# Negated row maxima put into spare rows of the query stack by DMA instead of a selection product

### What does this kernel compute?

```python
q, k = rms(x @ wq.T) * qn_w, rms(x @ wk.T) * kn_w      # per head of 16
s = (q @ k.T) * HD ** -0.5                             # 256 x 256 per head, causal mask
p = exp(s - rowmax(s)); o = (p @ v) / rowsum(p)
x = x + o @ wo.T
```

### Which lines change?

The key stack's rows 48 to 50 of each head hold 1.0, and the same rows of the transposed query stack `qT` receive the three parts of the negated maxima, so that the score product adds them. Two DMAs per sequence, issued by ScalarE after its copy of the transposed maxima, carry 24 rows each to three partitions of `qT` (one DMA for even heads, one for odd). The maxima are stored in the order (even or odd, part, head pair), and the four steps that split them become eight. `sel`, its making on GpSimd and the third product of each half of a score go. TensorE waits for the DMAs where it waited for the copy. `negT` moves into a reused buffer. The order lists are the same.

```diff
-        nstack, negT = sb("nstack", [P, 2, P], BF16), sb("negT", [P, SEQ], BF16)
-        npart = nstack[:, :, 0:3 * HEADS].rearrange("p q (h a) -> p q h a", h=HEADS)
+        nstack, negT = sb("nstack", [P, 2, P], BF16), in_T(SEQ // 2).bitcast(BF16)
+
+        npart = nstack[:, :, 0:3 * HEADS].rearrange("p q (r a m) -> p q a r m", r=2, a=3)
...
                         act.activation(negT[:, :], fb[2][:, 0:P].bitcast(BF16), ACT.Copy).then_inc(negT_ready.sem, 1)
+                        act.wait_ge(negT_ready.sem, negT_ready.at(t, b + 1))
+                        for r in range(2):
+                            act.dma_start(qT[r * 64 + 3 * HD:r * 64 + 3 * HD + 3, :, :],
+                                          negT[r * 3 * HEADS // 2:(r + 1) * 3 * HEADS // 2, :]
+                                          ).then_inc(neg_rows.sem, 16)
...
+                R.done(dve.memset(ks[:, :, 3 * HD:3 * HD + 3], 1.0))
...
-                            if n < 8:
-                                o, w = mx[:, 1, group(n)[0]:group(n)[-1] + 1:2], SEQ
-                            else:
-                                o, w = mx[:, 0, group(n)[0]:group(n)[-1] + 1:2], P
+                            first = n % 2 * (HEADS // 2) + group(n)[0] // 2
+                            w = SEQ if n < 8 else P
+                            o = mx[:, int(n < 8), first:first + TT // w]
...
-                        F.done(dve.tensor_scalar(npart[:, :, :, 0], mx[:, :, :], -1.0, None, ALU.mult))
+                        m_, r_ = (a[:, :, :].rearrange("p q (r m) -> p q r m", r=2) for a in (mx, mr))
+                        for q in range(2):
+                            F.done(dve.tensor_scalar(npart[:, q, 0, :, :], m_[:, q, :, :], -1.0, None, ALU.mult))
...
                     if h == 0:
-                        pe.wait_ge(negT_ready.sem, negT_ready.at(t, n // HEADS + 1))
+                        pe.wait_ge(neg_rows.sem, neg_rows.at(t, 32 * (n // HEADS + 1)))
...
-                        pe.matmul(bank[:, lo:lo + P], c.identb[:, :], c.mask[:, P:2 * P],
-                                  start=False, stop=False, skip_group_check=True)
-                        i = pe.matmul(bank[:, lo:lo + w], c.sel[:, h, :], negT[:, qs_:SEQ],
+                        i = pe.matmul(bank[:, lo:lo + P], c.identb[:, :], c.mask[:, P:2 * P],
                                       start=False, stop=True, skip_group_check=True)
```

More of the change, by code:

```diff
@@ L1099, in phase_bc @@
 def phase_bc(nc, c, out):
-    KF, KE, KR = 109, 17, TILES * SUB + 5 + 13 + 9 + 2 * sum(kind != "B" for kind, _ in FIRST_LOADS)
+    KF, KE, KR = 115, 17, TILES * SUB + 5 + 14 + 9 + 2 * sum(kind != "B" for kind, _ in FIRST_LOADS)
     PB = GROUP
@@ L1196, in phase_bc @@
         rsum = spare[:, 3 * TILES * SUB * 8:3 * TILES * SUB * 8 + 2 * TILES * SUB].rearrange("p (a s) -> p a s", a=2)
-        f_var, f_rstd, f_pool = count("f_var", 2), count("f_rstd", 2), count("f_pool", 5, 6)
+        f_var, f_rstd, f_pool = count("f_var", 2), count("f_rstd", 2), count("f_pool", 5, 3)
         b_var, b_rstd, b_pool = count("b_var", 1), count("b_rstd", 1), count("b_pool", 3)
@@ L1210, in phase_bc @@
         np_ready, negT_ps, negT_ready = count("np_ready", SEQS), count("negT_ps", SEQS, 4), count("negT_ready", SEQS, 4)
+        neg_rows = count("neg_rows", 32 * SEQS)
         P_ps, p_f, p_hi, pv_ps = (count(n, HEADS * SEQS) for n in ("P_ps", "p_f", "p_hi", "pv_ps"))
@@ L1503, in masks @@
                 pool.memset(c.mask[:, :], 0.0).then_inc(f_pool.sem, 1)
-                pool.memset(c.sel[:, :, :], 1.0).then_inc(f_pool.sem, 1)
-                pool.wait_ge(f_pool.sem, 2)
+                pool.wait_ge(f_pool.sem, 1)
                 pool.affine_select(out=c.mask[:, 0:P], in_=c.mask[:, 0:P], compare_op=ALU.is_ge, fill=-1e30, base=0,
@@ L1510, in masks @@
                                    base=0, pattern=[[1, P]], channel_multiplier=-1).then_inc(f_pool.sem, 1)
[L1512 to L1516, removed]
             run(pool, masks, {}, {}, lambda i, plan, before: {}, front, lambda t: {})
@@ L1939, in f @@
                         dve.wait_ge(mx_ready.sem, mx_ready.at(t, (b + 1) * 12))
-                        F.done(dve.tensor_scalar(npart[:, :, :, 0], mx[:, :, :], -1.0, None, ALU.mult))
+                        m_, r_ = (a[:, :, :].rearrange("p q (r m) -> p q r m", r=2) for a in (mx, mr))
+                        for q in range(2):
+                            F.done(dve.tensor_scalar(npart[:, q, 0, :, :], m_[:, q, :, :], -1.0, None, ALU.mult))
                         F.settle()
-                        F.done(dve.scalar_tensor_tensor(mr[:, :, :], mx[:, :, :], -1.0, npart[:, :, :, 0], ALU.mult,
-                                                        ALU.subtract))
+                        for q in range(2):
+                            F.done(dve.scalar_tensor_tensor(r_[:, q, :, :], m_[:, q, :, :], -1.0, npart[:, q, 0, :, :],
+                                                            ALU.mult, ALU.subtract))
                         F.settle()
-                        F.done(dve.tensor_copy(npart[:, :, :, 1], mr[:, :, :]))
+                        for q in range(2):
+                            F.done(dve.tensor_copy(npart[:, q, 1, :, :], r_[:, q, :, :]))
                         F.settle()
-                        dve.tensor_tensor(npart[:, :, :, 2], mr[:, :, :], npart[:, :, :, 1],
-                                          ALU.subtract).then_inc(np_ready.sem, 1)
+                        for q in range(2):
+                            i = dve.tensor_tensor(npart[:, q, 2, :, :], r_[:, q, :, :], npart[:, q, 1, :, :], ALU.subtract)
+                        i.then_inc(np_ready.sem, 1)
                     return f
@@ L2541, in program @@
         c.ident, c.identb = sb("ident", [P, P]), sb("identb", [P, P], BF16)
-        c.mask, c.sel = sb("mask", [P, 2 * P], BF16), sb("sel", [P, HEADS, P], BF16)
+        c.mask = sb("mask", [P, 2 * P], BF16)
         c.eps, c.scr = sb("eps", [P, 17]), sb("scr", [P, 5])
```

### What does the profiler show before the change?

One profiled execution on the slowest core, in us unless ns is written; L12 is line 12 of the kernel. 1 busy time (PEld: TensorE's weight loads), 2 busy tenths in 40 slices (PEclk: granted clock), 3 DMA queues, 4 the chain that ended last, 5 costly groups with the idle time before them and its releaser, 6 DMA issues.

```text
span 2782.1 us, 54669 instructions
## 1 busy us (share of the span) xinstructions
PE 2649.8 (95%) x21702; PEld 1822.9 (66%) x22016; DVE 1914.4 (69%) x4037; ACT 1849.0 (66%) x2877; POOL 367.0 (13%) x408
## 2 busy tenths in 40 slices
PE   3999979999999999999999999999999999999998
PEld 1666646666776677667766776677667766774665
DVE  5888855678767565766576657666666668668774
ACT  3777756656776676767676766676667666776744
POOL 4766530001010001000000001000100010011010
PEclk8999989999999999999999999999999999999999
DMA  2010135533342213221222222222222122211012
GB/s 70 24 32 27 51 120 209 182 135 133 116 148 76 84 67 105 76 93 66 98 91 86 77 81 90 93 69 81 97 88 82 66 84 84 77 62 31 28 34 78
DMA packets 59612, 235.86 MB, mean 85 GB/s; under 512 B 6696, under 2 KB 25184, under 8 KB 40800
## 3 DMA queue, kind: packets, MB, share of 16 engines
q1 hardware_dynamic: 57824, 228.14, 23.6%
q0 software_dynamic: 1536, 4.20, 0.5%
HBM read 200.57 MB, written 31.72 MB: 83 GB/s over the span
## 4 chain that ended last, share of the span: by engine, by line
PE 70%; ACT 7%; DVE 5%; issue 3%; POOL 1%; DMA 1%; DVEq 0%; SPq 0%; ACTq 0%
PE c_down L2432 20%; PE up L2417 19%; PE up L2164 12%; PE c_down L2489 4%; PE c_front L2173 2%; ACT L1679 2%; ACT g L1679 2%; PE c_front L2299 1%; PE c_front L2303 1%; PE c_front L2186 1%; ACT c_room L1568 1%; PE c_front L2276 1%; PE c_front L2258 1%; PE c_front L2164 1%; PE c_front L2301 1%
## 5 line engine op out<-in xcount | busy, mean ns | idle before, releaser
L2069 DVE TENSOR_TENSOR c_lo<-g,c_hi 128x512 bf16<-128x512 f32 x720 | 488.3, 695 | 263.8 <-ACT c_hi L1681 252.3
L1679 ACT ACTIVATE g<-up,b 128x512 f32<-128x512 f32 x508 | 347.8, 685 | 408.0 <-PE up L2417 390.5
L1681 ACT ACTIVATE c_hi<-g 128x512 bf16<-128x512 f32 x688 | 433.3, 630 | 24.6 <-PEq L139 2.7
L2432 PE MATMUL c_down<-ring,c_hi 128*128 128x256 bf16 x2048 | 352.5, 275 | 11.5 <-DVE c_lo L2069 6.6
L2417 PE MATMUL up<-xT,c_ring 128*128 128x512 bf16 x1437 | 349.7, 380 | 7.3 <-ACT g L1679 1.9
L2417 PE MATMUL up<-xT,ring 128*128 128x512 bf16 x1416 | 343.9, 380 | 9.2 <-ACT g L1679 4.0
L2432 PE MATMUL c_down<-c_ring,c_hi 128*128 128x256 bf16 x2048 | 347.3, 273 | 0.1
L2432 PE MATMUL c_down<-ring,c_lo 128*128 128x256 bf16 x1024 | 281.2, 275 | 0.0
L2432 PE MATMUL c_down<-c_ring,c_lo 128*128 128x256 bf16 x1024 | 279.1, 273 | 0.0
L2432 PEld LDWEIGHTS c_down<-ring,c_hi 128*128 128x128 bf16 x2048 | 198.6, 98 | 73.3 <-issue 10.3
L2417 PEld LDWEIGHTS up<-xT,c_ring 128*128 128x128 bf16 x1536 | 147.3, 98 | 141.1 <-ACT g L1679 3.7
(11 more groups left out here) (404 smaller groups left out, 5657.3 us busy)
## 6 DMA issues: line engine op xcount, KB each, us to landing
ring<-kept_dense SPq DMA_DIRECT2D x56, 1024.0 KB, 4.8
c_ring<-kept_dense SPq DMA_DIRECT2D x56, 1024.0 KB, 4.8
c_ring<-kept_experts SPq DMA_DIRECT2D x57, 512.0 KB, 3.3
room<-in_WB SPq DMA_DIRECT2D x16, 1024.0 KB, 6.9
c_ring<-kept_experts SPq DMA_DIRECT2D x23, 384.0 KB, 3.4
kept_dense<-ring SPq DMA_DIRECT2D x8, 1024.0 KB, 4.8
kept_dense<-c_ring SPq DMA_DIRECT2D x8, 1024.0 KB, 4.8
c_ring<-in_WC SPq DMA_DIRECT2D x9, 512.0 KB, 4.7
```

What stands on the lines that cost most here:

```text
L1679: act.activation(g[:, h % 4, :], ub[n % 2][:, :], ACT.Gelu, bias=bias).then_inc(g_ready.sem, 1)
L1681: act.activation(hi14[:, a, :], g[:, h % 4, :], ACT.Copy).then_inc(hi_ready.sem, 1)
L2069: dve.tensor_tensor(lo14[:, a, :], g[:, h % 4, :], hi14[:, a, :], ALU.subtract).then_inc(lo_ready.sem, 1)
L2432: m = pe.matmul(bank, (hi14, lo14)[xp][:, a, s * P:(s + 1) * P], r[:, wp, o + KC * P:o + CHUNK], start=(k == 0 and n == 0 and s % 2 == 0), ...
```

### How fast was the old version?

| | |
|---|---|
| median of 3 runs | 2784.06 us (2782.84 to 2784.78) |
| the profiled execution's own time | 2783.86 us |
| its span | 2782.1 us, 54669 instructions |
| TensorE products busy | 2649.8 us (95%), 21702 instructions |
| TensorE weight loads busy | 1822.9 us (66%) |
| VectorE busy | 1914.4 us (69%) |
| ScalarE busy | 1849.0 us (66%) |
| GpSimd busy | 367.0 us (13%) |
| chain of waits that ended last | TensorE 70%, ScalarE 7%, VectorE 5% |
| DMA | 235.86 MB, mean 85 GB/s |

### What happened to the run time?

Run time stayed within half a per cent, up by 0.41%.

The changed kernel takes 2793.21 us (median of 6 runs, 2792.2 to 2798.14) against 2783.25 us (6 runs of the kernel before). The ratio is 1.0041 with a 95% interval of 1.0029 to 1.0052: slower by about 10 us, with 42 us of product work on TensorE gone.

The account below looks back on a forecast made before the run. The prediction took TensorE to bound the kernel where the change acts. From 2784 us it took 40 us for products removed, added 26 us of stalls and 1 us, giving 2771 us, between 2758 and 2786.

Parts of the forecast that it names:

- the 1 us set for VectorE: VectorE's four extra small steps per sequence, about 0.2 us each, claimed mostly covered; the sum adds 1 us.
- What bounds the kernel: At the scores, TensorE was claimed the limit: busy 95% of the span, idle 6.9 us before the first product of a score.
- The gain: On TensorE, dropping one of three products per score half saves 0.165 us a score, 42 us for 256 scores, counted as 40.
- The length of the transfer: From ScalarE's copy to the first score: nearest small transfer 1.8 us; with two issues, ScalarE's wait and other traffic, 2.2 us.
- The stalls: TensorE waiting before each sequence's first score: 8 x 2.1 us in first sequences, 8 x 1.2 in second ones, together 26 us.
- The other side: Rows land 3.5 us after the copy, behind weight loads: 48 us stalls against 40, 2792 us; slower by over 0.2%: chance 0.12.

### Why was the prediction wrong?

It forecast 2771 us, faster by 13 us; measured were 2793.21 us, slower by 10 us and above the range of 2758 to 2786. The main cause is that TensorE stands still in each of the 16 sequences until the rows sent by DMA have landed: 35.9 us in all, with stretches at half clock behind the longer stalls. Taking only the DMAs and their wait out of the changed kernel brought it to 2753.0 us, 40 us less; adding only them to the kernel before brought that to 2827.97 us, 44 us more. Against the forecast's sum, the DMAs and their wait cost 40 us instead of 26, and the products that are gone brought 31 us instead of 40. These 14 and 9 us, less the 1 us set for VectorE, are the 22 us by which it missed.

- **What bounds the kernel.** The forecast took TensorE as the limit at the scores, from its 6.9 us of idle time there. That held for the kernel before. It did not ask how near ScalarE was. With TensorE's work cut and no DMAs, the weight loads before a score waited 26.6 us for exponentials instead of 15.1 us.
- **The gain, forecast 40 us.** The pace, 0.11 and 0.055 us a product, 0.165 us a score, was read rightly. But without the DMAs the change gained 31 us. This seems to include some 4.5 to 5.5 us that the forecast did not see: GpSimd no longer builds the selection matrix in the first dense tile (below). So the products brought some 26 us of the 42; a steady tile got 3.5 us shorter and not 5.3. The waits for ScalarE are part of the missing 16 us: 11.5 us more at the weight loads, which overlap with products, and 3.5 us more at the products. The rest was not traced.
- **The length of the transfer, forecast 2.2 us from the copy to the scores.** This is the step that failed. It was 3.1 us: 0.8 us until the second of two issues starts on ScalarE's queue, then 2.2 us from there to the score. The load that landed in 1.8 us was one DMA from the start of the kernel, and only 0.4 us were added to it for two issues, ScalarE's wait for its own copy and other traffic. With 3.1 us and all else as forecast, the stalls come to 41 us and the sum to 2786 us, the edge of the range.
- **The stalls, forecast 26 us.** They were 35.9 us. The forecast took a first sequence of a tile as uncovered (2.1 us) and a second one as covered for 1 us (1.2 us left). In the steady tiles the stalls were 2.2 and 0.88 us, but that they came near is luck: the transfer was 0.9 us longer and the dense units covered 0.9 and 2.2 us of it. Where the cover was less or the landing late, nothing made up for the length: 5.2 us in the first tile, where the rows took 5.5 us, 5.0 us in the seventh, where they took 4.6 us, then 3.3 us, and 2.5 and 3.5 us in the last. The order lists of the seventh and the last tile put none or one unit behind the copy.
- **Where the 10 us stand.** In the profiled executions the changed kernel is 4.5 us ahead at its first copy of the maxima, 1.0 us behind at that of the second tile, 0.3 us ahead at that of the sixth and 1.0 us behind at that of the seventh; at the end it is 9.7 us behind. So in the steady tiles it is about even, 3.1 us of stalls against 3.5 us gained, and it loses in the first tile and in the last two.
- **The clock was no term of the sum.** After the stall of 5.21 us the granted clock was 0.50 for at least 3 us, and six products took 2.77 instead of 1.46 us. Over the span the lower level holds some 78 us against 56 us. Stalls of 36.3 us cost 44 us in the kernel before with the DMAs added; that the difference is the clock was not isolated.
- **The other side.** The forecast named late rows, queued behind the weight loads, as the strongest way to a slower kernel, with 3.5 us after the copy and 2792 us, and gave a slower kernel 12%. The direction came true. That the time did is partly luck: it set 48 us of stalls against a gain of 40 us, and measured were 40 us of cost against 31 us. The landing was late beside heavy traffic in two sequences only (5.5 and 4.6 us, the DMA engines 74% and 68% busy with 254 and 263 GB/s); the other 14 needed 3.05 to 3.09 us, and in nine of them, read in the same way, the DMA engines were 3 to 5% busy.
- **Whose time it is.** The same DMAs, issued by ScalarE into a tile that nobody reads and waited for by nobody on TensorE, left the kernel at 2767.7 us, so the issue alone costs 15 us where nothing hides it. Issued by GpSimd, and waited for, they gave 2793.64 us, no better than by ScalarE. With the wait in place the issue is hidden behind it.
- **Cover does not give it all back.** With three or four units between the copy and the first scores the stalls fell from 35.9 to 3.8 us, but the kernel took 2780.07 us, not the 2753 us of the kernel without DMAs: TensorE's waits for the exponentials rose from 8.0 to 25.2 us. Moving the issue to GpSimd as well gave 2779.75 us. Of the 27 us between 2780 and 2753 us, these waits are 16 us, those for the Gelus 5 us, and 3.8 us are what is left of the stalls. What the shifted order costs without any DMAs, and what an order with other places for the units would give, was not tried.

### What carries over to other kernels?

A DMA of a few kilobytes between two steps of a chain costs its whole way from issue to landing, here 3.1 us against 0.05 us for a direct read of the copy, and that once per link; set it against the work removed by counting the cover in the order list of every tile, the first and last ones too. Issues on one queue follow one another (0.75 us each here), so two small DMAs are not one; whether one DMA, or two from two queues, would have come sooner was not tried. When the limiting engine loses work, look at once how near the next one is: ScalarE, 66% busy on average, took back a part of the gain inside the stage, and more when units were moved to cover the stall, which left the kernel 27 us above the one without DMAs.

### What did the runs show that was not expected?

VectorE was slower while GpSimd built a constant. In the kernel before, GpSimd fills the selection matrix just as the first dense tile starts, and VectorE's subtractions beside it take far longer than their fellows. Timeline of the kernel before:

```profile
401.90 2.44 POOL L1512 TENSOR_SCALAR_AFFINE_SELECT sel<-sel 128x2048 bf16<-128x2048 bf16 x1
404.42 2.87 POOL L1515 TENSOR_SCALAR_AFFINE_SELECT sel<-sel 128x2048 bf16<-128x2048 bf16 x1
```

```profile
402.41 3.02 DVE L1734 TENSOR_TENSOR c_ring<-room,c_ring 128x1024 bf16<-128x1024 f32 x1
405.35 2.48 DVE L2069 TENSOR_TENSOR c_lo<-g,c_hi 128x512 bf16<-128x512 f32 x1
```

And of the changed kernel:

```profile
402.04 1.22 DVE L1734 TENSOR_TENSOR c_ring<-room,c_ring 128x1024 bf16<-128x1024 f32 x1
403.18 0.69 DVE L2074 TENSOR_TENSOR c_lo<-g,c_hi 128x512 bf16<-128x512 f32 x1
```

3.02 and 2.48 us against 1.22 and 0.69 us. VectorE's first addition of the gated biases starts at 543.7 us in the kernel before and at 544.2 us with only the DMAs added to it, but at 539.1 us in the changed kernel and at 538.2 us in the one without DMAs. So some 4.5 to 5.5 us of the gain seem to come from the constant, before a single score is made. That the two overlap in time is shown, and the long times of VectorE are in both kernels that build the constant and in none of the six that do not; no run took out the constant alone.
